# Reordering the attention of two image groups and moving one group's expert gating from GpSimd to VectorE

## The diff under test

Nothing that is computed changes. The edits are:

- VectorE, ScalarE and TensorE take the first scores of group 0 before the last sampling steps (8 to 11 of unit 3), and the first two maxima and exponentials with them.
- TensorE transposes the first probabilities before the tap convolution of group 1, and centres group 1 before the products of group 0's first images.
- The load of ScalarE's exponential table moves from before the first exponentials to the sampling stage.
- VectorE centres group 0 right after its attention result, ahead of group 1's maxima, and makes group 0's second choice before group 1's attention result.
- GpSimd computes group 0's gates before the last power step and no longer multiplies the expert outputs by them. VectorE does this, reading the expert outputs from PSUM, and ScalarE no longer copies them.
- The sum over experts for three images of group 1 is made by three halving additions in place of one reduction over a strided axis.

```diff
@@ gpsimd
             root(0, 1)
-            root(1, 1)
             pool.wait_ge(chosen[0], 1)
             pool.wait_ge(den_ready[0], 1)
             gates(pool, link, 0)
-            pool.wait_ge(ex_out, B4)
-            for a in range(HALVES):
-                pool.tensor_tensor(GE[0][:, a], GE[0][:, a], GR[:, 0, a * B4:a * B4 + B4].rearrange("p b e -> p e b").unsqueeze(
-                    3).broadcast_to([P, E, B4, O]), ALU.mult).then_inc(ge_ready[0], 1)
-            pool.wait_ge(ex_out, B4 + 1)
+            root(1, 1)
+            pool.wait_ge(ex_out, 1)
@@ scalar
             tents(3)
+            act.activation(warm[:], zerob[0:1, 0:1], ACT.Exp)
             tents(4)
@@ scalar
                 samples_out(3, 0)
                 samples_out(3, 1)
                 qkv_out(0)
+                exps(0, 0)
                 samples_out(3, 2)
+                exps(0, 1)
                 if run_general:
                     general(1)
-                act.activation(warm[:], zerob[0:1, 0:1], ACT.Exp)
-                exps(0, 0)
-                exps(0, 1)
                 probabilities_out(0, 0)
-                probabilities_out(0, 1)
                 squares(1)
                 exps(0, 2)
+                probabilities_out(0, 1)
                 exps(0, 3)
                 probabilities_out(0, 2)
+                probabilities_out(0, 3)
                 tokens_out(1, 0)
-                probabilities_out(0, 3)
                 qkv_out(1)
@@ scalar
                 gate_exps(0)
-                experts_out(0, 0)
-                experts_out(0, 1)
                 tokens_out(1, 1)
-                experts_out(0, 2)
-                experts_out(0, 3)
                 gates_out(0)
@@ vector
                 normalize(0)
+                maxima(0, 0)
+                maxima(0, 1)
                 samples_out(3)
                 if run_general:
                     general(1)
-                maxima(0, 0)
                 conv_tokens(1)
-                maxima(0, 1)
+                maxima(0, 2)
                 variance(1)
-                maxima(0, 2)
                 maxima(0, 3)
                 normalize(1)
                 attended(0)
+                center(0)
                 maxima(1, 0)
                 maxima(1, 1)
                 maxima(1, 2)
-                center(0)
                 maxima(1, 3)
                 logits(0)
                 choose_first(0)
+                choose_second(0)
+                denominators(0)
                 attended(1)
                 center(1)
-                choose_second(0)
-                denominators(0)
+                dve.wait_ge(share_step[0], 3)
+                for b in range(B4):
+                    dve.wait_ge(moe_done[0], b + 1)
+                    dve.tensor_tensor(GE[0][:, :, :, b], EX[0][b].rearrange("p (a e o) -> p a e o", a=HALVES, e=E),
+                                      GR[:, 0].rearrange("p (a b) e -> p a b e", a=HALVES)[:, :, b].unsqueeze(3).broadcast_to(
+                                          [P, HALVES, E, O]), ALU.mult).then_inc(ge_ready[0], 1)
                 logits(1)
@@ vector
                 dve.wait_ge(ge_ready[1], B4 - 1)
-                dve.tensor_reduce(MO[:, :, 0:B4 - 1], GE[1][:, :, 0:B4 - 1].rearrange("p a b e o -> p a b o e"), AX.X,
-                                  ALU.add).then_inc(mo_dve, 1)
+                ge = GE[1][:, :, 0:B4 - 1]
+                n = E // 2
+                while n > 1:
+                    link(dve.tensor_tensor(ge[:, :, :, 0:n], ge[:, :, :, 0:n], ge[:, :, :, n:2 * n], ALU.add), mo_dve_step)
+                    n //= 2
+                dve.tensor_tensor(MO[:, :, 0:B4 - 1], ge[:, :, :, 0], ge[:, :, :, 1], ALU.add).then_inc(mo_dve, 1)
@@ tensor
                 pe.wait_ge(dist_x, NU)
-                sample(3, 0, 5)
+                sample(3, 0, 3)
                 transpose_tokens(0, 0)
-                sample(3, 5, 8)
+                sample(3, 3, 5)
                 queries_keys(0)
                 values(0)
+                sample(3, 5, 8)
+                scores(0, (0, 1))
                 sample(3, 8, 11)
-                pe.wait_ge(wxy_ready, 3 * NU)
                 if run_general:
                     general(1)
-                scores(0, (0, 1))
+                transpose_probabilities(0, 0)
                 conv_taps(1)
-                transpose_probabilities(0, 0)
                 scores(0, (2, 3))
+                center_tokens(1)
+                transpose_probabilities(0, 1)
                 weigh_values(0, 0)
-                transpose_probabilities(0, 1)
-                center_tokens(1)
                 weigh_values(0, 1)
                 transpose_probabilities(0, 2)
-                transpose_tokens(1, 0)
                 weigh_values(0, 2)
                 transpose_probabilities(0, 3)
+                transpose_tokens(1, 0)
                 queries_keys(1)
@@ tensor
                 open_result(1)
-                pe.wait_ge(ex_out, B4)
-                fill(bank(5), 2)
                 transpose_gates(0)
-                fill(bank(5), 2)
+                fill(bank(6), 2)
                 experts(1, 0)
                 experts(1, 1)
                 add_bias(0)
-                fill(bank(5), 3)
+                fill(bank(7)[:, HW:], 3)
                 sum_experts(0)
+                sum_experts(1)
                 fill(bank(5), 2)
-                sum_experts(1)
                 transpose_gates(1)
```

More of the change, by code:

```diff
@@ L190, in part_rows @@
             return range(q.start, q.stop, q.step or 1)
-        FAR_BANK = (7, 4)
+        FAR_BANK = (7, 7)
         FB = [bank(i)[:, 0:KS * P] for i in FAR_BANK]
@@ L243, in hybrid_block @@
             "chosen", "den_ready", "share_step", "gates_ready", "gates_t", "gt_ready", "moe_done", "ge_ready", "y_t", "y_ready")
-        ex_out, mo_step, mo_pool, mo_dve = (sem(n) for n in ("ex_out", "mo_step", "mo_pool", "mo_dve"))
+        ex_out, mo_step, mo_pool, mo_dve, mo_dve_step = (
+            sem(n) for n in ("ex_out", "mo_step", "mo_pool", "mo_dve", "mo_dve_step"))
         f_py, f_step, f_parts, f_t, f_ct, f_xb, f_px, f_dist, f_tent, f_bc, f_p, f_acc, f_s = (
@@ L985, in general @@
                 else:
-                    pe.wait_ge(wxy_ready, 3 * NU)
+                    pe.wait_ge(qk_ready[0], 2)
                 for half in range(HALVES):
@@ L1136, in experts @@
                         pe.wait_ge(logits_read[0], 1)
-                        pe.wait_ge(ex_out, B4 - 1)
+                        pe.wait_ge(ge_ready[0], B4 - 1)
                     pe.wait_ge(ew_in, 16)
@@ L1168, in sum_experts @@
                 def sum_experts(a):
-                    pe.wait_ge(ge_ready[0], a + 1)
+                    pe.wait_ge(ge_ready[0], B4)
                     for e in range(E):
```

## The program it belongs to

```python
x = x + L0_conv_ref(gn(x), offset_w, offset_b, conv_weight)      # deformable: bilinear samples, 9 taps, dilation 2
t = to_tokens(x)                                                  # [8, 256, 32]
t = t + attn(ln_t(t), Wq, Wk, Wv)                                 # one head of 32, causal softmax
t = t + ffn(ln_t(t), router_w, router_b, expert_w, expert_b)
x = from_tokens(t)

def ffn(x, router_w, router_b, expert_w, expert_b):               # E = 8 experts, K = 2 chosen
    router_probs = softmax(x @ router_w + router_b)
    top_p, top_i = top_k(router_probs, 2)
    top_p = top_p / sum(top_p)
    expert_out = einsum('bnd,edc->bnec', x, expert_w) + expert_b
    return einsum('bnk,bnkc->bnc', top_p, take_along_axis(expert_out, top_i[..., None], axis=2))
```

## Baseline

| what | value |
|---|---|
| time, median of 3 runs | 101.27 us (99.02, 101.27, 108.42) |
| profiled execution: its time, its span | 99.0 us, 96.8 us |
| mean granted TensorE clock | 0.958 of full speed |
| busy: PE, DVE, ACT, POOL | 83.7, 61.9, 48.2, 28.7 us |
| chain that ended last, by engine | PE 52%, DVE 31%, ACT 6%, issue 6%, POOL 2% |
| power step, POOL L380, four times | 1658 ns each |

### Its profile

One profiled execution on the slowest core, in us unless ns is written; L12 is line 12 of the kernel. 1 busy time (PEld: TensorE's weight loads), 2 busy tenths in 40 slices (PEclk: granted clock), 3 DMA queues, 4 the chain that ended last, 5 costly groups with the idle time before them and its releaser, 6 DMA issues.

```text
span 96.8 us, 3244 instructions
## 1 busy us (share of the span) xinstructions
PE 83.7 (86%) x1356; PEld 63.1 (65%) x1357; DVE 61.9 (64%) x149; ACT 48.2 (50%) x106; POOL 28.7 (30%) x47
## 2 busy tenths in 40 slices
PE   5999987888999999998999978499799976999720
PEld 1358655877897776687785657297399654569420
DVE  1586587599799987089104123506947977999960
ACT  3266688563899687006187343733883370130100
POOL 7681078891000000006000001500060068925500
PEclk9999999999999999999999999999999579589997
DMA  2990000000000000000000000000000000000012
GB/s 34 329 344 20 0 7 0 7 0 7 0 10 0 10 0 7 0 0 7 0 7 0 0 0 0 0 0 7 0 0 0 0 0 0 7 0 0 3 56 62
DMA packets 2080, 2.23 MB, mean 23 GB/s; under 512 B 624, under 2 KB 1808, under 8 KB 2064
## 3 DMA queue, kind: packets, MB, share of 16 engines
q1 hardware_dynamic: 1776, 1.87, 6.0%
q10 hardware_dynamic: 288, 0.13, 0.5%
HBM read 1.74 MB, written 0.26 MB: 21 GB/s over the span
## 4 chain that ended last, share of the span: by engine, by line
PE 52%; DVE 31%; ACT 6%; issue 6%; POOL 2%; DVEq 0%
PE PS L956 13%; PE PS L919 8%; DVE WXY L664 6%; PE PS L860 6%; PE PS L967 6%; PE PS L848 5%; PE PS L1121 4%; ACT soft L528 4%; DVE MO L828 3%; DVE oh L772 2%; PE PS L894 2%; DVE LG L778 2%; PE PS L1080 2%; DVE soft L788 2%; ACT soft L532 2%
## 5 line engine op out<-in xcount | busy, mean ns | idle before, releaser
L664 DVE SCALAR_TENSOR_TENSOR WXY<-PS,TX 128x432 f32<-128x432 f32 x36 | 20.0, 598 | 5.5 <-PE PS L919 4.6
L380 POOL TENSOR_TENSOR ls_rstd<-ls_var,half_pow 128x8 f32<-128x8 f32 x4 | 6.6, 1658 | 51.2 <-DVE ls_var L735 36.3
L956 PE MATMUL PS<-WXY,XD 64*64 64x192 f32 (+5 forms) x352 | 19.5, 305 | 0.4 <-issue 0.4
L919 PE MATMUL PS<-CT,selb 64*64 64x144 bf16 x354 | 17.5, 224 | 1.8 <-issue 0.8
L919 PEld LDWEIGHTS PS<-CT,selb 64*64 64x64 bf16 x354 | 14.3, 106 | 5.1 <-issue 4.0
L956 PEld LDWEIGHTS PS<-WXY,XD 64*64 64x64 f32 x352 | 12.0, 132 | 1.1 <-issue 0.7
L435 ACT ACTIVATE TX<-PS,K 128x432 f32<-128x432 f32 x12 | 7.4, 619 | 3.1 <-PE PS L919 2.9
L528 ACT ACTIVATE soft<-PS,smin 128x128 f32<-128x128 f32 (+1 forms) x16 | 5.6, 417 | 5.6 <-DVE smin L755 5.6
L448 ACT ACTIVATE S<-PS 128x480 f32<-128x480 f32 (+1 forms) x12 | 6.0, 538 | 2.2 <-PE PS L956 2.2
L1121 PE MATMUL PS<-VA,soft 128*128 128x33 f32 x48 | 6.4, 272 | 0.8 <-ACT soft L532 0.5
L1121 PEld LDWEIGHTS PS<-VA,soft 128*128 128x128 f32 x48 | 6.0, 191 | 1.7 <-ACT soft L532 1.6
(11 more groups left out here) (137 smaller groups left out, 140.5 us busy)
## 6 DMA issues: line engine op xcount, KB each, us to landing
KCAST<-consts SPq DMA_DIRECT2D x1, 320.0 KB, 4.7
OW<-offset_w SPq DMA_DIRECT2D x1, 288.0 KB, 3.5
out<-X SPq DMA_DIRECT2D x2, 128.0 KB, 2.4
K<-consts SPq DMA_DIRECT2D x1, 223.0 KB, 4.3
CW<-conv_w SPq DMA_DIRECT2D x1, 192.0 KB, 4.6
AW<-attn_w SPq DMA_DIRECT2D x1, 192.0 KB, 4.5
X<-x ACTq DMA_DIRECT2D x1, 128.0 KB, 2.8
X<-x SPq DMA_DIRECT2D x1, 128.0 KB, 2.6
```

The source lines that it names most:

```text
L380: pool.tensor_tensor(ls_rstd[:, t], ls_var[:, t], half_pow[:], ALU.pow).then_inc(ln_pow[t], 1)
L664: dve.scalar_tensor_tensor(WXY[:, v % 3, Q_ROW.index(q), kx], unit_bank(n, q), -2.0 if q == 2 else 2.0, TX[:, n % NTX], ALU.mult, ALU.mult ...
L919: ins = mm(unit_bank(n, q)[rows, ky * CW16:ky * CW16 + CW16], selb[rows, k % KG, rows], CT[rows, q, k // KG, t, at:at + CW16], start=True, ...
L956: ins = mm(to, XD[rows, t, r].rearrange("p e n -> p (e n)"), w, start=opens, stop=closes, skip_group_check=True)
```

## Forecast, written ahead of the run

VectorE was taken to set the end in the last third, alternating with one GpSimd power step. Losses of 3.3 us against returns of 3.2 and 0.8, likelier 0.3 us shorter, gave 98.8 us beside 99.0, range 96.8 to 101.5.

## Timing with the edit

The changed kernel took 105.2 us (median of 4 runs, 104.5 to 109.6). Against the kernel before, the ratio is 1.06, with a 95% interval of 1.050 to 1.070: it is slower. The profiled execution took 105.2 us with a span of 103.4 us, against 99.0 and 96.8.

What follows compares the result with a forecast made beforehand.

Steps and rivals of the forecast that it cites:

- Moved steps: VectorE: centring group 0 before group 1's maxima, four 0.4 us steps; second choice 1.3 us more, gates from PSUM 0.6 more.
- The return from GpSimd: Group 1's choice on VectorE: two small steps, slowed while GpSimd's gating ran, shorten once it goes, returning 3.2 us.
- The sum over experts: VectorE's last reduction, 2.77 us, becomes additions of about 2.0 us: 0.8 less, perhaps partly lost beside GpSimd's additions.
- The first part: Early order: first scores about 51.8 us, group 1's convolution about 2 us later, its queries unchanged; gain 0 to 0.3 us.
- TensorE's last steps: End of the kernel: VectorE was taken to set the end; TensorE's last steps got no term.
- return of 4.0 us: On VectorE late in the kernel: 3.2 us from GpSimd's gating going and 0.8 from the last reduction as additions.
- a loss of 3.3 us: Second part, on VectorE: logits about 1.4 us later, second choice 1.3 us more, gates from PSUM 0.6 us more.

## Afterwards

### Why the prediction was wrong

The prediction was 98.8 us, with 0.17 for slower by over 2%; the kernel took 105.2 us. Step by step, along the two traces (after minus before, at the same point of the work):

| point of the work | difference, us | step since the last point |
|---|---|---|
| group 0's attention result starts on VectorE (67.52, before 66.22) | +1.30 | +1.30 |
| group 1's maxima start (70.51, 67.38) | +3.13 | +1.83 |
| group 0's logits are read (78.79, 73.02) | +5.77 | +2.64 |
| group 1's logits are read (87.77, 80.24) | +7.53 | +1.76 |
| group 1's gates are done (92.33, 88.05) | +4.28 | -3.25 |
| their application to group 1 starts (93.03, 88.08) | +4.95 | +0.67 |
| VectorE's sum is done (97.55, 92.77) | +4.78 | -0.17 |
| the last product starts (99.34, 92.92) | +6.42 | +1.64 |

**The step that failed: TensorE's clock was left out.** The prediction priced the centring of group 0 ahead of group 1's maxima at its own four steps, and gave TensorE's clock no term. The moved steps left TensorE idle for 1.94 us, where it had been idle for 0.1 before; a wait of 0.58 us behind it stood there in both kernels. Its granted clock went from 1.00 to 0.50, from the 2.4 to the 1.2 GHz level, at 72.8 us, and stayed there until 93.3 us. On the way to the logits of group 0 the transposes, the products with the values and the router's product stand on the chain one behind the other, and at half clock this stretch took 2.64 us more. This is the main cause of the measured outcome. The time from the start of group 0's attention result on VectorE to the reading of its logits shows it in five kernels:

| kernel | us | clock in this stretch |
|---|---|---|
| before | 6.80 | 1.00 |
| changed | 11.27 | 0.50 from 72.8 us |
| changed, idle stretch filled with spare multiplications | 8.63 | 1.00 |
| changed, centring moved back | 6.80 | 1.00 |
| before, centring moved, idle stretch filled | 8.63 | 1.00 |

So the moved steps cost 1.83 us and the clock 2.64 us. In the times: with the spare multiplications alone the changed kernel took 101.5 to 103.0 us (median 102.6) in place of 105.2. That is 2.6 us of some 6 by the medians and 3.7 by the profiled executions, though the order of every other engine is the same. With the centring moved back and all else changed the kernel took 100.3 and 100.9 us. In the kernel before, the centring moved alone made 104.9 us at best out of 99, and with the same stretch filled it made 100.6 us, though on another chip, where the kernel before took 100.5 to 101.5.

The Trainium skill says in TensorE: Matmul & The Clock Gate, section What's actually happening, that "the default state is throttled, and activity releases the throttle", and in HAM oscillation — how this bites in real kernels it describes bursts that start at the low clock because the engine waited between them. The traces agree on the two levels and on the fall behind an idle stretch. They do not show that a busy engine has the full clock: from 74 to 86 us TensorE was busy for 11.91 of 12 us and its clock stayed at 0.50.

**Moved steps: right.** Centring ahead of the maxima was put at about 1.7 us and took 1.83. The second choice and the gating on VectorE ahead of group 1's logits were put at 1.9 us together and took 1.76.

**The return from GpSimd: right for the chain, but most of it did not reach the end.** The two small steps of group 1's choice that had lasted 1.73 and 1.89 us beside GpSimd's gating took 0.23 us each, and the chain from group 1's logits to its gates shortened by 3.25 us, against the 3.2 forecast. The Trainium skill, SBUF — State Buffer, section SBUF: two separate sides, states that a VectorE operation with two inputs in SBUF and a GpSimd operation that reads SBUF exclude each other for a whole instruction. The trace agrees: the two slow steps had such inputs, and each ended 0.1 us behind one of GpSimd's two gating instructions of 1.96 us. How much of the 3.25 us reached the end is said below.

**The sum over experts: too small a gain.** The prediction put 0.8 us, the trace shows 0.17. The additions over 768, 384 and 192 elements took 1.48, 0.69 and 0.36 us, where the neighbouring steps had suggested 2.0 us together. GpSimd's own additions for the fourth image stood beside them: the one over 128 elements took 1.05 us in place of 0.46 before, and the one over 64 took 0.51 in place of 0.32. So both engines were held up. That each held up the other is read from these durations and was not tested apart.

**The first part: a loss of up to 1.3 us in place of a gain of 0 to 0.3.** The first scores came at 52.2 us (51.8 forecast, 51.6 before) and the tap convolution 2.6 us later (2 forecast); the convolution's lateness was absorbed, as forecast. Group 1's queries, though, were expected when they came before. Group 1's tokens are now transposed behind group 0's last transpose of probabilities, and TensorE then waits 0.64 us for ScalarE's copy ahead of the queries: they start 1.2 us later than before, of which 0.34 us was already there at 44 us, from the start of the kernel. With the early order of the kernel before put back, the kernel took 105.5 to 106.5 us, so the loss stands without this part; what it costs by itself stays open, as that kernel's mean granted clock was lower (0.85 to 0.88 against 0.90 to 0.92).

**TensorE's last steps: the second step that failed.** The prediction let VectorE's sum set the end, so that its whole return of 4.0 us would reach the time. In TensorE's list the products of group 1's experts, then group 0's sum over experts (3.7 us), stand ahead of the transpose of group 1's gates, its copy and its bias, before as after. Measured from the reading of group 1's logits, this row is as long as it was, at half clock for a part of it in both kernels: the sum starts 6.1 us behind the reading in both (86.32 and 93.87 us), and TensorE is ready for the last product 11.6 us behind it in both. Before, VectorE's sum came 12.5 us behind the reading, and TensorE waited 1.06 us for it. Now it comes 9.8 us behind, and TensorE's row ends last. So the way from this reading to the last product took 11.57 us in place of 12.68: of the return of 4.0 us, 1.1 reached the end. This follows from the two traces. The runs show that the row sets the end: with the gates transposed ahead of the sum, on top of the filled stretch, the gap between VectorE's sum and the last product fell from 1.55 to 0.36 us. The clock has a share in it. With the idle stretch filled the clock was back at 1.00 at 89.0 us, 4.0 us behind the reading, where in the changed kernel it came back 5.5 us behind, and the way took 10.81 us. With the centring moved back VectorE's sum ended at 92.62 us, sooner than before, and the last product started at 94.53, with the clock at 0.50 from 81.8 to 88.6 us. No run held the full clock through this row, so the shares of its order and of the clock are not told apart.

The sum of the prediction's terms (a loss of 3.3 us against a return of 4.0) was nearly balanced. Against it stand three differences: the clock ahead of group 0's logits (2.64 us, no term), the return (1.1 us in place of 4.0, as TensorE's row ended last), and the first part (a loss of up to 1.3 us in place of a gain of up to 0.3). The wait of 0.67 us for the experts' products in the table adds nothing to these, as VectorE's sum no longer ended last.

### What to carry to other kernels

Before steps are moved ahead of something that TensorE waits for, look in the timeline for what TensorE has left to do meanwhile; when the move opens an idle stretch of some 2 us, price the work behind it at half clock as well as at full, or fill the stretch with spare multiplications and measure. When a chain on one engine is made shorter, follow the row of work on the other engine that runs beside it and ends at the same consumer: it had 1.1 us of slack here, and that was all of the 4.0 us that could be won. The gain within the chain, from ending a conflict between two engines, can be read straight from the rows of the slowed steps; it came back to within 0.1 us.

### What the runs showed of the hardware

- An idle stretch of 1.94 us, with 0.58 us more a little later, was followed by half clock from 72.8 to 93.3 us, although TensorE was busy for 17.9 of the 19 us from 74 to 93: at half clock its own instructions last longer and fill the time. With the idle time filled, the clock was 1.00 until 82.2 us. In the filled kernel it fell again behind an idle stretch of 1.86 us.
- An idle stretch does not decide it alone. In the kernel before TensorE was idle for 1.4 us from 60.4 us and kept 1.00, and its clock fell at 75.1 us, after five microseconds in which it was busy almost throughout. In the profiled execution of the kernel before with the centring moved alone, the same wait of 1.4 us, up to 62.3 us, was followed by half clock from 63.8 to 67.2 us.
- Steps of 128x64 that read two operands from SBUF lasted 1.73 and 1.89 us beside GpSimd instructions of 1.96 us, but the reduction of 128x64 beside them took 0.22 us, and the gating steps that read PSUM took 0.63 us beside a GpSimd instruction of 1.05.
